# V and Q projections as whole groups on all 128 partitions, the first chunk's among the K tiles, and a later schedule of the FFN groups

## The edit

Q and V groups are no longer split by halves of the rows: each is 8 matmuls on 128 partitions and 512 columns into one bank, issued in one go, and a group goes to either bank of pm in turn. The four V and four Q groups of chunk 0 move into the first part, among K tiles 20 to 30, where they also use the banks of O, which nothing else uses yet. FFN groups stay as 16 steps on half the rows and use both banks. The number of FFN groups per chunk goes from 0, 0, 1, 3, 5, 7, 8, 8 to 0, 0, 0, 2, 4, 6, 8, 12. The planner weighs a whole group as 1.75 and an FFN group as 2.0 where both had 16 steps of 1 (in new units 0.125 each). Loads of Wv, Wq and w8 move to K tiles 8, 16 and 28; the casts of Wk are spread among the first tiles, TensorE waits for them piece by piece, the second transpose is put ahead of the first K tile, and ScalarE does one small Identity activation at its start.

```diff
--- before.py
+++ after.py
-FFN = (0, 0, 1, 3, 5, 7, 8, 8)
+WHOLE = 8
+FFN = (0, 0, 0, 2, 4, 6, 8, 12)
...
+    def banks(self):
+        self.bank, self.before = {}, {}
+        last, turn = [None] * 4, 0
+        for e in self.seq:
+            if e[0] not in ("tr", "v", "q", "xt", "f"):
+                continue
+            key, part = self.split(e)
+            if e[0] == "tr":
+                at = (e[1] % 2,)
+            elif e[0] in ("v", "q") and part is None:
+                turn = 1 - turn
+                at = (turn + 2 if key in self.soon else turn,)
+            elif part in (None, (0, 0)):
+                at = (0, 1)
+            else:
+                continue
+            self.bank[key] = at[0]
+            self.before[key] = sorted({last[b] for b in at if last[b]}, key=str)
+            for b in at:
+                last[b] = key
...
+        soon = {20 + j: ("v", j) for j in range(4)}
+        soon.update({27 + f: ("q", 0, f) for f in range(NPAIR)})
+        self.soon = set(soon.values())
+            if 2 <= i + 1 < NT:
...
+            if i in soon:
+                add(soon[i])
+            for at, kind in ((8, "wv"), (16, "wq"), (28, "w8"), (31, "cst")):
...
+        def add(e, by, after=-1):
+            if e not in self.soon:
+                whole = e[0] in ("v", "q") and (e[1] // 4 if e[0] == "v" else e[1]) < WHOLE
+                groups.append({"e": e, "w": 0.45 if e[0] == "xt" else 1.75 if whole else 2.0, "by": by,
+                               "after": after, "half": not whole})
         for c in range(NC):
             for f in range(NPAIR):
-                by = min(at[c, 2 * f, 0] - 5, at[c, 0, 2 * c + 1] if f else NU)
                 before = NPAIR * c + f - NQ
                 after = self.ends[before // NPAIR, 2 * (before % NPAIR) + 1] if before >= 0 else -1
-                groups.append({"e": ("q", c, f), "w": 16.0, "by": by, "after": after})
+                add(("q", c, f), min(at[c, 2 * f, 0] - 5, at[c, 0, 2 * c + 1] if f else NU), after)
             for j in range(4):
-                by = at[c, 0, 2 * c + (j in (1, 2))]
-                groups.append({"e": ("v", 4 * c + j), "w": 16.0, "by": by, "after": -1})
-        dues = [at[c, 0, 0] + NH * (2 * c + 2) * (j + 1) // FFN[c] - 4 for c in range(NC) for j in range(FFN[c])]
+                add(("v", 4 * c + j), at[c, 0, 2 * c + (j in (1, 2))])
+        dues = [at[c, 0, 0] + (NH * (2 * c + 2) - (12 if c == NC - 1 else 0)) * (j + 1) // FFN[c] - 4
+                for c in range(NC) for j in range(FFN[c])]
         for n, by in enumerate(dues):
-            after = self.ends[self.token(n) // 4, NH - 1] + LAG if n >= 4 else -1
-            groups.append({"e": ("xt", n), "w": 2.0, "by": by - 6, "after": -1})
-            groups.append({"e": ("f", n), "w": 16.0, "by": by, "after": after})
+            add(("xt", n), by - 6)
+            add(("f", n), by, self.ends[self.token(n) // 4, NH - 1] + LAG if n >= 4 else -1)
...
+            if g["half"] and e[0] != "xt":
+                open_group.extend(e + (half, k) for half in (0, 1) for k in range(8))
+            elif e[0] == "xt":
                 all_later(("pl", "pn", "pm", "pq"))
-                open_group.append(e)
+                seq.append(e)
+                now["end"] = now["u"]
+                prepare(e[1] + 1)
             else:
-                open_group.extend(e + (half, k) for half in (0, 1) for k in range(8))
+                seq.append(e)
+                have.add(e)
+                now["whole"] = now["u"]
...
+            if now["end"] > u - (2 if g["half"] else 1) or g["half"] and now["whole"] > u - 2:
+                return False
...
+                if open_group:
+                    credit -= 0.125
+                    step()
+                    continue
+                g = next((g for g in groups if may(g, u)), None)
+                if g is None:
+                    credit = min(credit, 0.5)
+                    break
+                if not g["half"] or g["e"][0] == "xt":
+                    if credit < g["w"] / 2:
                         break
-                    g = next((g for g in groups if may(g, u)), None)
-                    if g is None:
-                        credit = min(credit, 2.0)
-                        break
-                    begin(g)
...
+    def psum(key):
+        b = plan.bank[key]
+        return O[:, b - 2, :] if b >= 2 else pm[:, b, :]
...
+        a.wait_ge(s_half, 1)
+        a.activation(warm[:], nhalf[:], AF.Identity)
...
+        def half_rows(part, group, left, right, done):
+            half, k = part
             if half == 1 and k == 0:
-                t.wait_ge(s_half1, 2 * n + 2)
+                t.wait_ge(s_half1, 2 * group + 2)
             for r in (0, 1):
-                g = r ^ half ^ n % 2
...
+                        if i == 0 and m == 0 and k % 2 == 0:
+                            t.wait_ge(s_wkc[k // 2 % 2], k // 4 + 1)
...
+                if part is None:
+                    for k, (left, right) in enumerate(operands):
+                        ins = t.matmul(psum(key), left, right, start=(k == 0), stop=(k == 7))
+                    ins.then_inc(done, 1)
+                else:
+                    half_rows(part, halves - 1, *operands[part[1]], done)
```

More of the change, by code:

```diff
@@ L58, in __init__, with split, ended @@
         for e in self.seq:
-            kind = e[0]
-            if kind in ("q", "f", "v") and e[-2:] != (1, 7):
+            key = self.ended(e) if e[0] in ("v", "q", "f") else e
+            if key is None:
                 continue
[L62 to L65, removed]
+            for name in (e[0],) + (("gate",) if e[0] in ("gt", "gm", "out") else ()):
                 self.place[name, key] = count.get(name, 0)
                 count[name] = count.get(name, 0) + 1
-            if kind == "xt":
-                self.place["turned", key] = count.get("nth", 0) % 2
+        self.banks()
+    @staticmethod
+    def split(e):
+        n = 3 if e[0] == "q" else 2
+        return e[:n], e[n:] or None
+    def ended(self, e):
+        key, part = self.split(e)
+        return key if part in (None, (1, 7)) else None
+    def banks(self):
[4 more added lines that the diff above has]
+                continue
+            key, part = self.split(e)
+            if e[0] == "tr":
[11 more added lines that the diff above has]
+                last[b] = key
     def at(self, *key):
         return self.place[key[0], key]
-    def bank(self, *key):
-        return self.place["bank", key]
     def pieces(self, u):
@@ L84, in pieces @@
         return ((4 * c + 1, 128, 0), (4 * c + 2, 256, 256))
[L86 to L91, removed]
     def gate(self, *key):
@@ L163, in second_part @@
         groups = self.fillers()
-        have = set()
+        have = set(self.soon)
         open_group = []
@@ L168, in second_part @@
         outs = []
-        now = {"u": -1, "end": -9}
+        now = {"u": -1, "end": -9, "whole": -9}
         def later_upto(upto):
@@ L212, in begin @@
             e = g["e"]
-            if e[0] == "xt":
+            if g["half"] and e[0] != "xt":
+                open_group.extend(e + (half, k) for half in (0, 1) for k in range(8))
+            elif e[0] == "xt":
                 all_later(("pl", "pn", "pm", "pq"))
-                open_group.append(e)
-            else:
-                open_group.extend(e + (half, k) for half in (0, 1) for k in range(8))
+                seq.append(e)
+                now["end"] = now["u"]
+                prepare(e[1] + 1)
+            else:
+                seq.append(e)
+                have.add(e)
+                now["whole"] = now["u"]
         def step():
             e = open_group.pop(0)
-            if e[0] == "f" and e[2:] == (0, 7):
+            key, part = self.split(e)
+            if e[0] == "f" and part == (0, 7):
                 all_later(("th", "gate"))
             seq.append(e)
[L224 to L228, removed]
+            if part == (1, 7):
+                have.add(key)
                 now["end"] = now["u"]
@@ L231, in step @@
                     later.append((now["u"] + 4, ("th", e[1])))
-        def weight(e):
-            return 2.0 if e[0] == "xt" else 1.0
         def pace(u):
             most = 0.0
-            w = sum(weight(e) for e in open_group)
+            w = 0.125 * len(open_group)
             r, v = 0.0, u
@@ L295, in second_part @@
             while credit > 0.0:
-                if not open_group:
-                    if now["end"] > u - 2:
-                        break
-                    g = next((g for g in groups if may(g, u)), None)
-                    if g is None:
-                        credit = min(credit, 2.0)
-                        break
-                    begin(g)
-                if credit < weight(open_group[0]):
-                    break
-                credit -= weight(open_group[0])
+                if open_group:
[8 more added lines that the diff above has]
```

(141 more changed lines are left out.)

10 lines of the change are left out of this document (4 added, 6 removed).

## The program it belongs to

```python
xn = layernorm(x)                                # x: (4, 4096, 1024) float32
# attention: 16 heads of 64, causal over all 4096 positions of a batch
q, k, v = split(xn @ qkv_weights)
a = softmax(causal(q @ k.T / 8))
s = a @ v
# int8 FFN: per row amax/127 scale, round, int8 x int8 matmul, scales, bias
g = silu(quantized_matmul(xn, weight_q) * x_scale * weight_scale + bias)
out = x + s * g
```

## Where the time went without the edit

| | |
|---|---|
| time, median of 3 runs | 779.08 us (778.72 to 780.81) |
| profiled execution, its own time | 781.64 us |
| span of its slowest core (core 6); all cores | 779.3 us; 770.3 to 779.3 us |
| mean granted TensorE clock of that core | 0.967 |
| PE busy | 611.2 us (78%) |
| ACT busy | 572.6 us (73%) |
| DVE busy | 391.8 us (50%) |
| POOL busy | 238.6 us (31%) |
| the exponential, ACT L687, 576 times | 505.1 us, 978 ns each |

### Its profile

The page is one execution under the profiler, slowest core; times in us unless marked ns, Lnnn a source line. Parts: engine busy times, 40 slices in busy tenths (PEclk is TensorE's granted clock), DMA queues, the critical chain, the costliest instruction groups (busy, mean ns, idle before and its releaser), DMA issues.

```text
span 779.3 us, 34159 instructions; the slowest of 8 cores (770.3 to 779.3 us)
## 1 busy us (share of the span) xinstructions
PE 611.2 (78%) x14464; PEld 464.9 (60%) x14464; DVE 391.8 (50%) x737; ACT 572.6 (73%) x659; POOL 238.6 (31%) x346
## 2 busy tenths in 40 slices
PE   0999766788798888878888767887777878877773
PEld 0888654677676776655565555555555556655552
DVE  2887611564555556563444465423676351465452
ACT  2666420245455656689999987999898899999993
POOL 2677410111222222432122242311444230233332
PEclk9999987999999999999999998999999899999998
DMA  8799620111011112422022223211233211223121
GB/s 253 236 221 264 195 90 8 22 23 40 19 37 36 36 37 63 101 73 64 17 64 64 73 74 84 63 43 39 83 110 83 92 30 43 64 85 110 58 70 43
DMA packets 31413, 62.52 MB, mean 80 GB/s; under 512 B 3360, under 2 KB 14624, under 8 KB 31264
## 3 DMA queue, kind: packets, MB, share of 16 engines
q1 hardware_dynamic: 27712, 56.64, 25.1%
q0 software_dynamic: 3120, 3.15, 2.7%
q10 hardware_dynamic: 432, 0.56, 0.3%
HBM read 49.32 MB, written 8.39 MB: 74 GB/s over the span
## 4 chain that ended last, share of the span: by engine, by line
ACT 34%; PE 29%; issue 17%; DVE 9%; DMA 5%; POOL 4%; SPq 0%; DVEq 0%; POOLq 0%; ACTq 0%
ACT eT L687 33%; PE pm L707 17%; PE sT L742 4%; PE O L815 4%; PE sT L793 3%; DMA xst<-x 3%; DMA w8s<-wk 1%; DVE z L614 1%; DVE v_aug L599 1%; DVE mv L573 1%; DVE qT L605 1%; ACT th L680 1%; PE pm L727 1%; DVE oS L634 1%; POOL z L530 1%
## 5 line engine op out<-in xcount | busy, mean ns | idle before, releaser
L687 ACT ACTIVATE eT<-sT 128x1024 bf16<-128x1024 f32 (+1 forms) x576 | 505.1, 978 | 146.0 <-PE sT L793 144.2
L793 PE MATMUL sT<-qT,kT 64*128 64x512 bf16 (+3 forms) x1152 | 222.9, 368 | 74.1 <-ACT eT L687 59.3
L815 PEld LDWEIGHTS O<-v_aug,eT 64*128 64x128 bf16 x8448 | 218.0, 95 | 60.0 <-issue 27.4
L815 PE MATMUL O<-v_aug,eT 64*128 64x65 bf16 x8448 | 234.2, 191 | 19.6 <-issue 7.4
L793 PEld LDWEIGHTS sT<-qT,kT 64*128 64x128 bf16 x1152 | 71.9, 94 | 138.8 <-issue 128.9
L538 POOL TENSOR_SCALAR_AFFINE_SELECT eT<-eT 128x256 bf16<-128x256 bf16 x128 | 57.4, 450 | 310.2 <-ACT eT L687 310.2
L707 PE MATMUL pm<-w8s,xqT 64*128 64x256 bf16 x1024 | 101.5, 270 | 5.7 <-issue 2.8
L707 PE MATMUL pm<-xnT,Wq 64*128 64x256 bf16 x1024 | 91.3, 278 | 11.7 <-PE pm L707 3.5
L634 DVE TENSOR_REDUCE oS<-O 128x260 f32<-128x520 f32 x64 | 44.7, 698 | 85.5 <-PE O L815 84.9
L707 PE MATMUL pm<-Wv,xnT 64*128 64x256 bf16 x1024 | 70.5, 278 | 14.7 <-PE pm L707 5.1
L550 POOL TENSOR_TENSOR xnT<-xnT,xres 128x512 f32<-128x512 f32 x32 | 45.4, 1418 | 109.9 <-DVE xnT L624 99.0
(11 more groups left out here) (41 smaller groups left out, 436.0 us busy)
## 6 DMA issues: line engine op xcount, KB each, us to landing
xst<-x SPq DMA_DIRECT2D x32, 512.0 KB, 9.8
x<-x SPq DMA_DIRECT2D x32, 512.0 KB, 4.6
xres<-xr SPq DMA_DIRECT2D x32, 256.0 KB, 3.4
out<-xnT SPq DMA_DIRECT2D x32, 256.0 KB, 2.3
qT<-qT SPq DMA_DIRECT2D x64, 64.0 KB, 2.0
Wq<-wk SPq DMA_DIRECT2D x2, 512.0 KB, 9.2
w8s<-wk SPq DMA_DIRECT2D x2, 512.0 KB, 11.1
Wv<-wv POOLq DMA_DIRECT2D x1, 1024.0 KB, 22.6
```

What stands on the lines that cost most here:

```text
L687: a.activation(eT[u % NE][:, used], sT[u % 2][:, used], AF.Exp, scale=0.125).then_inc(s_exp, 1)
L793: ins = t.matmul(sT[u % 2][:, base + o:base + 512], kT[64 * r:64 * r + 64, at:at + 2, :].rearrange("p a m -> p (a m)"), qT[64 * r:64 * r + ...
L815: ins = t.matmul(O[:, r, 65 * it:65 * it + 65], eT[u % NE][64 * r:64 * r + 64, base + 128 * it:base + 128 * it + 128], v_aug[64 * r:64 * r ...
```

## Timing with the edit

The edit cost 1.8% of the run time.

The changed kernel took 792.69 us (median of 4 runs, 792.25 to 795.78) where the kernel before took 779.72 us: a ratio of 1.0175, 95% interval 1.0144 to 1.0205. It is slower, by 1.4 to 2.1%; 764 us was forecast.

What follows compares the result with a forecast made beforehand. TensorE was taken to bound the kernel up to about unit 160, ScalarE behind it. The terms -14 - 22 + 16 + 5 summed to -15 us, giving 764 us, range 746 to 782.

Steps and rivals of the forecast that it cites:

- the next group need not wait until VectorE has emptied pm: V and Q groups: with the change, a group no longer waits for VectorE to empty pm; no separate size given.
- TensorE sets the pace up to unit 160 (the first of chunk 4), ScalarE behind it: Whole kernel: TensorE limits up to about unit 160 (366 us); behind that ScalarE, busy 87.3 of 90 and 122.8 of 130 us.
- Less per group, and a cheap chunk 0, 36 us in all: Chunks 0 to 3: 14 us gained in chunk 0, 22 us in chunks 1 to 3, with 0.5 us saved per group.
- A whole group takes 1.75 to 1.95 us of TensorE, a half-row group 2.3: V and Q groups on TensorE: whole 1.75 to 1.95 us, estimated from 0.061 us per 256-column K matmul; half-row 2.3 us.
- Whole groups in late chunks cost 0.8 us of ScalarE each, 20 of them: Where ScalarE is the limit: about 20 whole groups leave it without scores, 0.8 us each, 16 us lost.
- How much filler work the late chunks hold: About 20 whole groups where ScalarE limits; two FFN groups fewer in chunks 1 to 3, four more in chunk 7.
- The FFN list, 5 us: Chunk 7: four more FFN groups cost some 5 us.
- The strongest way to the other side: Whole groups cost ScalarE over 1.5 us each, chunk 7 becomes TensorE-bound: 50 us back, 793 us; chance of slower 0.16.

## Looking back

### Why the prediction was wrong

**The main cause.** The change makes chunks 0 to 3 (the first 160 of the 576 units) faster by 77 us and chunks 4 to 7, where ScalarE's exponentials set the pace, slower by 86 us. Two things above all stop the supply of scores there. First, 25 V and Q groups are issued in one go; each holds TensorE for about 1.9 us, and ScalarE, with two score buffers, was idle for 37.3 us in front of the exponentials behind them. With only the V and Q groups of chunks 4 to 7 in small steps again, at nearly the same places, the kernel took 757.26 us (ratio to before 0.9665, against 1.0175 for the change). Second, TensorE waits in front of the FFN's transposes until VectorE, busy quantising the next rows, has emptied the previous FFN group: 31.6 us of idle ScalarE, against 2.2 before. With only those transposes kept four units away from that group the kernel took 770.42 us (ratio 0.9835). Either of the two alone, taken away, makes the kernel faster than the one before.

They are not all of it. Of 94.9 us of idle ScalarE in chunks 4 to 7 (19.0 before), 24.0 stand at the FFN steps (7.7 before), and no run took these away: with late V and Q in small steps and all half-row work kept four units away from the end of an FFN group (758.33 us) 48.6 us were left, 23.4 of them at the FFN steps.

**The step that failed.** For the stretch where ScalarE sets the pace the sum had 16 + 5 = 21 us of loss: 0.8 us for each of 20 whole groups and 5 us for FFN groups, and nothing for waits on VectorE, because with two banks "the next group need not wait until VectorE has emptied pm". The loss was 86 us: the whole groups were more and dearer (25 at 1.5 us), and the wait that the sum left out was about as large (31.6 us). The gain ahead of it was put at 36 us and was 77.

**TensorE sets the pace up to unit 160 (the first of chunk 4), ScalarE behind it: right as a reading of the kernel before.** Its chunks 4 to 7 had 19 us of idle ScalarE in 393.

**Less per group, and a cheap chunk 0, 36 us in all: right in direction, half the size.** 77 us came in chunks 0 to 3, 2 of them given back in the K part. The forecast counted TensorE time saved per group (0.5 us) and not what groups did to the exponentials. The kernel before also issued its early V and Q groups in one go, two units or less apart for the most part, through one pair of banks, and had 95 us of idle ScalarE at them. After the change it was 41. Its timeline at 205 us:

```profile
204.08 0.69 DVE L605 CAST qT<-pm 128x512 bf16<-128x512 f32 x1
...
204.92 1.66 PE L707 MATMUL pm<-Wv,xnT 64*128 64x256 bf16 x16 [2.79 <-DVE qT L605]
...
206.73 1.89 PE L707 MATMUL pm<-Wv,xnT 64*128 64x256 bf16 x16
...
208.95 0.70 ACT L687 ACTIVATE eT<-sT 128x640 bf16<-128x640 f32 x1 [5.61 <-PE sT L793]
```

One V group, waiting for the emptying of the group before and then running for 3.7 us, leaves ScalarE idle for 5.61 us. (It ran that long because the granted clock was 0.50 from 205.2 to 208.6 us; the half-row groups of the forecast's rows took 2.3.) Whole groups that alternate between two banks do not wait so: in the trace after the change none waits for VectorE. And there are fewer of them early on, 31 where there were 51. Putting chunk 0's eight groups among the K tiles was forecast at 14 us, with 15 us more for the K part; undone alone, it cost 0.5 to 0.9% (799.44 us; by ratios 4 us, by medians 7), and the K part had been longer by 5.4 us only.

**A whole group takes 1.75 to 1.95 us of TensorE, a half-row group 2.3: right, but not by the working given.** It took 1.90 us. The working had 0.061 us for a K matmul of 256 columns; 16 times that is 0.98 us. The estimate comes out only if two K matmuls ran side by side in that row, which the forecast does not say; the spacing inside a whole group, 0.217 us for 512 columns and so 0.108 us for 256, agrees with that, as the K matmuls of that row started (1.70 - 0.279) / 27 = 0.053 us apart.

**Whole groups in late chunks cost 0.8 us of ScalarE each, 20 of them: right mechanism, too small.** There were 25, and they cost 37.3 us, 1.5 each. At the full clock it was 1.26 us for each whole group of the program (51 of them on the slowest core), and 2.93 us on average for the five whose idle time fell on the half clock for the most part or in part. A group in one go costs about as much early as late (41.4 us for 31 in chunks 0 to 3); only there the kernel before had paid more.

**How much filler work the late chunks hold: counted too low, and not what cost the time by itself.** The sum had about 20 whole groups there, two FFN groups fewer in chunks 1 to 3 and four more in chunk 7. In fact 25 whole groups ran in chunks 4 to 7, 13 of them V groups where there had been none, and seven FFN groups more than before. Before, V work had been done by 323 us, where ScalarE was not the limit; the new plan spreads it over the whole program. The forecast read the due dates in the diff and not what order they give. The amount alone is not the cause: with the same 13 V and 30 FFN groups in chunks 4 to 7, but V and Q in small steps, the kernel took 757.26 us. Why the planner now waits longer was not isolated: it is neither the groups among the K tiles nor the size of the late groups nor the FFN list, as each of the three undone left 13 V groups there (and 28 to 30 FFN groups).

**The FFN list, 5 us: about right.** With the old list alone the kernel took 788.90 us, 1.1% (9 us) less by ratios and 4 us by medians. Chunk 7 alone would have said 18 us; the other chunks take most of that back.

**"The next group need not wait until VectorE has emptied pm": true of whole groups alone.** The transposes and everything on half the rows (the FFN groups) still need both banks of pm at once, and nothing was said of the order in which VectorE works. Where the FFN group in them ends while VectorE still has 1 to 4 us of the next rows' quantising ahead of the emptying, TensorE stops, 19 times for 31.3 us in chunks 4 to 7. The new plan makes FFN groups short (3 to 7 units, where most had 7 to 12) and mostly starts the next transposes two units later, just when VectorE is at that. The kernel before mostly started them two units later, too, but the quantising was through by the end of the FFN group in 19 of 22 cases, against 6 of 29 after (each on its slowest core). When late V and Q ran in steps and only the transposes were kept away, the wait went over to the V and Q steps (30.1 us) and the kernel took 775.21 us; with all half-row work kept away it took 758.33 us. The Trainium skill, "TensorE: Matmul & The Clock Gate", section "Architectural detail: the array is 16× 32×32, not 1× 128×128", says that VectorE works its queue strictly in order; the timelines here agree: at 711 us the emptying (z, L672) starts only when the quantising and the gate's operations ahead of it are through, 5.1 us after the last of the FFN's matmuls.

**The strongest way to the other side was given as 793 us, the time that came, by luck.** It was put down to more than 1.5 us per whole group, with the change of row tiling, and a chunk 7 bound by TensorE, beside an early gain of 36 us. The first is nearly what happened (1.5), though the change of tiling is a small part of it (some 0.2 us, below); the second not: in chunk 7 TensorE was busy for 107 of 142 us. It was held up at single places, not full. And the early gain was 77 us. Sixteen in a hundred for slower was too little for a sum of two large terms with opposite signs.

### What to carry to other kernels

Where an engine is fed through two buffers, what counts is the longest time for which its feeder is away, not the feeder's load: a block of filler longer than one step of the fed engine costs at least the difference every time (here 1.26 us for a block of 1.90 us beside exponentials of about 1 us), while the same groups in small steps cost 13.0 us in place of 37.3. When work is moved in a planner-made order, count what each stage holds before and after, not what the dates say. A wait for a buffer that another engine empties in its own order isn't removed by delaying the one instruction that shows it: look at what will stand next in line for that buffer.

### What was not expected of the hardware

The granted clock was lower where there were more stops. From chunk 4 on, including the end of the program, the slowest core was at the half clock (1.2 GHz) for 84 us after the change and for 25 us before; with the late V and Q groups in small steps it was 46 us, and with the transposes kept away 47 (each on its slowest core). After the stop of 4.63 us that ends at 711.9 us (core 2) the granted clock was 0.54 up to 715 us. Windows of chunks 4 to 7, after and before (busy time of PE, PEld, DVE, ACT, POOL; then granted clock):

```profile
294.00:778.00 484.00, 373.13 (x8737) 256.21 (x8729) 243.82 (x442) 389.14 (x447) 144.75 (x152) 0.92 0.22 68
```

```profile
369.00:762.00 393.00, 313.12 (x8424) 219.97 (x8422) 191.19 (x353) 374.05 (x433) 117.47 (x131) 0.98 0.24 68
```

The Trainium skill, same page, section "HAM oscillation — how this bites in real kernels", tells of a matmul kernel whose waits for DMA bring TensorE back to the half clock at every tile of its loop. The lower clock beside more waits, here for VectorE, agrees with it; how much of the 86 us lost in chunks 4 to 7 it made by itself was not measured.

A whole group's eight matmuls of 512 columns took 1.90 us, the last of them 0.379 us; so they started (1.90 - 0.379) / 7 = 0.217 us apart, also right behind work on half the rows. The Trainium skill's formula for the isolated gap, in "Back-to-back issue gap" of the same page, gives 0.216 us for 512 columns, and the trace agrees. Changing between 64 and 128 partitions costs nothing inside the group, but a little at its ends. On core 2, in all 25 groups from chunk 4 on, the scores behind a group start 0.311 us after its last matmul does, some 0.1 us more than one matmul of 512 columns takes; and in 21 of them the first matmul starts 0.12 us after the 65-column one in front of it, where a matmul on half the rows follows such a one after 0.015 us (median). That is some 0.2 us a group, an estimate from these differences.
